# Cross-attention with layer norm: output-weight turns and a value tile moved out of the prologue, and a re-ordered last unit

### What is the reference?

```python
# x (8, 224, 512), ctx (8, 750, 512), 16 heads of 32, all float32
q = heads(x @ Wq.T + bq); k = heads(ctx @ Wk.T + bk); v = heads(ctx @ Wv.T + bv)
att = softmax(q @ k.T / sqrt(32))
out = x + (merge(att @ v) @ Wo.T + bo)
out = (out - mean(out)) / sqrt(var(out) + 1e-5) * gamma + beta
```

### Which lines change?

In the prologue, the turns of output-weight tiles 1, 2 and 3 and value tile 2 are taken out and put into batch 0 at steps 9, 18, 20 and 1. Wo is loaded in two halves, the second into the buffer of `y`. SyncE loads the next context ahead of unit 0's stack, and unit 1's first stack is filled by DMAs that GpSimd issues. In the last batch, the gamma products of the batch before go behind the last row maximum, and their beta additions and stores follow. In the tail, three of unit 30's six attends go ahead of the turn of the last maxima. VectorE adds two heads by three additions each in place of a reduction. GpSimd adds the first four tiles of unit 31, in place of their matmuls with ones. Unit 31's scaling is done by halves of the queries, and GpSimd adds the last beta of half 0.

```diff
+    FIRST = {1: ("V", 2), 9: ("W", "o", 1), 18: ("W", "o", 2), 20: ("W", "o", 3)}
+    FIRST_ATTENDS = 3
+    SUMMED_TILES = 4
+    HALVES_STEP = 12
     TAIL = {NU - 3: {"copy": 0, ("invert", 0): 1, ("invert", 1): 2, "scale": 3, "high": 4, "low": 5},
-            NU - 2: {**{("attend", k): max(k, 1) for k in range(KT)}, "sum_keys": 5, ...
+            NU - 2: {**{("attend", k): max(k - FIRST_ATTENDS + 1, 0) for k in range(KT)}, "sum_keys": 5, ...
-            NU - 1: {"copy": 11, ("invert", 0): 12, ("invert", 1): 13, "scale": 14, "high": 15, "low": 16}}
+            NU - 1: {"copy": 11}}
-                ("W", "v", 2), ("W", "v", 3), ("K", 3, 0), ("W", "o", 0), ("V", 0), ("W", "o", 1), ("W", "o", 2), ("V", 1),
-                ("W", "o", 3), ("V", 2)]
+                ("W", "v", 1), ("Q", 1), ("W", "v", 2), ("W", "v", 3), ("K", 3, 0), ("W", "o", 0), ("V", 0), ("V", 1)]
-        found.update(OUTPUT if not known or b > 0 else {})
+        found.update(OUTPUT if not known or b > 0 else FIRST)
+        wo_in = (w_in[:, 3, 0:WO_HALF], y[:])
...
@@ SyncE: start
-            load_w("o", Wo)
+            load_wo_half(0)
+            sp.wait_ge(bias_turned, 1)
+            load_wo_half(1)
             sp.wait_ge(task_saved, prologue.index(("Q", 0)) + 1)
-            fill_stack(0)
             load_ctx(1, 0)
+            fill_stack(sp, 0, stacked[0])
             load_x(1)
...
-            sp.wait_ge(task_saved, prologue.index(("Q", 1)) + 1)
-            fill_stack(1)
             load_resid(0)
@@ SyncE: each batch
+                if b == LAST:
+                    sp.wait_ge(task_saved, after(("O", 1)))
+                    load_resid(b)
                 if has_output(b):
                     for q in range(2):
                         store_half(q)
...
@@ TensorE
                     if k == UNITS - 1:
-                        pe.wait_ge(attn_low_saved, UNITS * batch + UNITS)
+                        pe.wait_ge(attn_low_saved, UNITS * batch + UNITS + (q if batch == LAST else 0))
...
+            def sum_last():
+
+                u, g = NU - 1, UNITS - 1
+                for k in range(SUMMED_TILES, KT + 1):
+                    if k == KT:
+                        pe.wait_ge(first_tiles_added, SUMMED_TILES - 1)
                     for h in range(HG):
                         c = DK * h
+                        last = nc.tensor.matmul(ps_scores[c:c + DK, 0, BANK_COLS:BANK_COLS + NQ], ones[0:KP, :],
+                                                probsT[0:KP, g % 2, h, k, :] if k < KT else head_sums[0:KP, g % 2, h, :],
+                                                start=(k == SUMMED_TILES), stop=(k == KT), tile_position=(0, c))
+                last.then_inc(sums_ready, 1)
...
+                    if b == B and s == 0:
+                        for k in range(FIRST_ATTENDS):
+                            attend(NU - 2, (NU - 2) % UNITS, k, LAST, LAST % 2)
                     u = unit_before(b, g, 1)
                     if u is not None:
                         if s % UNIT == 0:
...
@@ VectorE
+                        if batch == LAST:
+                            dve.wait_ge(stored, 2 * DMA * LAST)
                     nc.vector.scalar_tensor_tensor(y[0:QP, q], bank[0:QP, :], 1.0 / (WSCALE * WSCALE), resid[0:QP, q],
...
             def sum_head(u, g, h):
                 dve.wait_ge(probs_ready, PIECES * u + 3 * h + 3)
-                nc.vector.tensor_reduce(head_sums[0:KP, g % 2, h, :], probsT[0:KP, g % 2, h].rearrange("p k q -> p q k"),
-                                        AX.X, ALU.add).then_inc(last_sums_ready, 1)
+                nc.vector.tensor_tensor(pairs, probsT[0:KP, g % 2, h, 0:3, :], probsT[0:KP, g % 2, h, 3:6, :],
+                                        ALU.add).then_inc(pairs_added, 1)
+                dve.wait_ge(pairs_added, n + 1)
+                nc.vector.tensor_tensor(head_sums[0:KP, g % 2, h, :], pairs[:, 0], pairs[:, 1], ALU.add).then_inc(two_added, 1)
+                dve.wait_ge(two_added, n + 1)
+                nc.vector.tensor_tensor(head_sums[0:KP, g % 2, h, :], head_sums[0:KP, g % 2, h, :], pairs[:, 2],
+                                        ALU.add).then_inc(last_sums_ready, 1)
+
+            def last_unit_by_halves():
...
+                invert_sums(u, 0)
+                scale_half(0)
+                invert_sums(u, 1)
+                low_half(0)
+                scale_half(1)
+                low_half(1)
...
-                    if has_output(b) and s in GAMMA_STEPS:
+                    if has_output(b) and b != LAST and s in GAMMA_STEPS:
                         dve.wait_ge(gamma_turned, 1)
                         times_gamma(GAMMA_STEPS.index(s), b - 1)
-                        if isinstance(b, int) and b == B:
-                            last_beta(GAMMA_STEPS.index(s), b - 1)
+                    if b == B and s == GAMMA_STEPS[1]:
+                        last_beta(1, b - 1)
+                    if b == B and s == 0:
+                        for q in range(2):
+                            times_gamma(q, LAST - 1)
@@ GpSimd
+            def add_first_tiles():
+
+                u, g = NU - 1, UNITS - 1
+                pool.wait_ge(sums_ready, u - 1)
+                for k in range(1, SUMMED_TILES):
+                    pool.wait_ge(probs_ready, PIECES * u + HG * (k // 2 + 1))
+                    if k > 1:
+                        pool.wait_ge(first_tiles_added, k - 1)
+                    nc.gpsimd.tensor_tensor(head_sums[0:KP, g % 2], probsT[0:KP, g % 2, :, 0, :] if k == 1 else head_sums[0:KP, g % 2],
+                                            probsT[0:KP, g % 2, :, k, :], ALU.add).then_inc(first_tiles_added, 1)
+
...
+            pool.wait_ge(task_saved, prologue.index(("Q", 1)) + 1)
+            fill_stack(pool, 1, stacked_by_pool)
             pool.wait_ge(rows_loaded, 3 * DMA)
...
+                        if b == B and s == 4:
+                            add_first_tiles()
+                            for q in range(2):
+                                plus_beta(q, LAST - 1)
```

More of the change, by code:

```diff
@@ L93, in build @@
     SPREAD_FROM = NU - UNITS
+    FIRST_ATTENDS = 3
+    SUMMED_TILES = 4
+    HALVES_STEP = 12
     TAIL = {NU - 3: {"copy": 0, ("invert", 0): 1, ("invert", 1): 2, "scale": 3, "high": 4, "low": 5},
-            NU - 2: {**{("attend", k): max(k, 1) for k in range(KT)}, "sum_keys": 5, "copy": 6, ("invert", 0): 7, ("invert", 1): 8,
+            NU - 2: {**{("attend", k): max(k - FIRST_ATTENDS + 1, 0) for k in range(KT)}, "sum_keys": 5, "copy": 6, ("invert", 0): 7, ("invert", 1): 8,
                      "scale": 9, "high": 10, "low": 10},
-            NU - 1: {"copy": 11, ("invert", 0): 12, ("invert", 1): 13, "scale": 14, "high": 15, "low": 16}}
+            NU - 1: {"copy": 11}}
     HIGH_STEP, LOW_STEP = STAGES["high"][1], STAGES["low"][1]
+    LAST_GAMMA_STEP = STEPS - 1
     GAMMA_STEPS = (3 * UNIT + 2, 3 * UNIT + 5)
@@ L104, in build @@
     SPLIT_KINDS = ("ctxT", "xT", "K", "Q", "W")
-    prologue = [("W", "k", 0)] + [("ctxT", i) for i in range(3)] + [("xT", 0), ("xT", 1), ("W", "k", 1), ("W", "k", 2), ("K", 0, 0),
[4 rows of a table removed]
+    prologue = [("W", "k", 0), ("ctxT", 0), ("ctxT", 1), ("ctxT", 2), ("xT", 0), ("xT", 1), ("W", "k", 1), ("W", "k", 2),
[3 rows of a table added]
     PRO = len(prologue)
@@ L161, in tasks_before @@
             return PRO + sum(len(tasks_of(i)) for i in range(b))
-        return PRO - len(OUTPUT) + (len(OWN) + len(NEXT) + len(OUTPUT)) * b
+        return PRO + len(FIRST) - len(OUTPUT) + (len(OWN) + len(NEXT) + len(OUTPUT)) * b
     def splits_before(b):
-        return len([t for t in prologue if t[0] in SPLIT_KINDS]) + len([t for t in {**OWN, **NEXT}.values() if t[0] in SPLIT_KINDS]) * b
+        found = prologue + ([] if isinstance(b, int) and b == 0 else list(FIRST.values()))
+        return len([t for t in found if t[0] in SPLIT_KINDS]) + len([t for t in {**OWN, **NEXT}.values() if t[0] in SPLIT_KINDS]) * b
     def inputs_of(t):
@@ L266, in build @@
         token_high_saved, token_low_saved, split_seen = sem("token_high_saved"), sem("token_low_saved"), sem("split_seen")
-        w_loaded = {w: [sem(f"w{w}{f}_loaded") for f in range(DT if w == "k" else 1)] for w in "qkvo"}
+        w_loaded = {w: [sem(f"w{w}{f}_loaded") for f in range(DT if w == "k" else 1)] for w in "qkv"}
+        wo_loaded = [sem(f"wo{i}_loaded") for i in range(2)]
         bias_loaded, rows_loaded, bias_turned = sem("bias_loaded"), sem("rows_loaded"), sem("bias_turned")
@@ L270, in build @@
         stacked = [[sem(f"stacked{g}_{h}") for h in range(HG)] for g in range(UNITS)]
+        stacked_by_pool = [sem(f"stacked_by_pool{h}") for h in range(HG)]
         stored = sem("stored")
@@ L399, in tokens_turned, with fill_stack @@
             return of[:, :, :, start:start + padded_rows(t)]
+        def fill_stack(eng, g, filled):
+            for h in range(HG):
+                rows_of_h = slice(DK * h, DK * h + DK)
```

(54 more changed lines are left out.)

39 lines of the change are left out of this document (25 added, 14 removed), and 4 rows, old and new, of the table prologue.

### What did one profiled run look like?

How to read it: one execution, slowest core, us unless ns; L and a number is a source line. 1 busy time by engine, 2 the same in 40 slices (tenths; PEclk the granted TensorE clock), 3 DMA queues, 4 the chain that set the end, 5 groups by cost and what they waited for, 6 DMA issues and landing times.

```text
span 642.0 us, 13640 instructions
## 1 busy us (share of the span) xinstructions
PE 617.8 (96%) x5217; PEld 422.1 (66%) x5217; DVE 480.1 (75%) x680; ACT 350.5 (55%) x673; POOL 453.5 (71%) x443
## 2 busy tenths in 40 slices
PE   9989999999999999999999999999999999999994
PEld 7756676766666667766666666666677666665542
DVE  4677677777887688776887678876888788765895
ACT  4524566565565456564665655654565656443661
POOL 9401686975878588785879858785887878866853
PEclk9999999999999999999999999999999999999998
DMA  9367633663256613754137631566136431330011
GB/s 298 127 180 166 148 85 73 125 149 67 63 112 140 147 42 89 162 138 107 28 87 162 146 77 47 128 148 143 35 89 165 99 66 40 96 91 21 2 50 37
DMA packets 96016, 67.02 MB, mean 104 GB/s; under 512 B 69892, under 2 KB 82192, under 8 KB 95952
## 3 DMA queue, kind: packets, MB, share of 16 engines
q1 hardware_dynamic: 95952, 66.16, 41.9%
HBM read 24.52 MB, written 3.67 MB: 44 GB/s over the span
## 4 chain that ended last, share of the span: by engine, by line
PE 81%; DVE 15%; issue 2%; ACT 1%; POOL 0%; POOLq 0%; DVEq 0%
PE ps_task L595 36%; PE ps_task L646 11%; PE ps_scores L606 11%; PE ps_scoresT L630 10%; DVE top L912 6%; PE ps_task L554 4%; PE ps_task L672 2%; PE ps_scores L595 2%; DVE attn_sums L919 2%; DVE attn_parts L934 2%; DVE y L881 1%; DVE stats L884 1%; DVE parts L869 1%; PE ps_scores L574 1%; PE ps_scores L658 1%
## 5 line engine op out<-in xcount | busy, mean ns | idle before, releaser
L793 ACT ACTIVATE probsT<-ps_scoresT 125x448 f32<-125x448 f32 x384 | 203.8, 545 | 200.6 <-PE ps_scoresT L630 198.9
L912 DVE TENSOR_REDUCE top<-ps_scores 112x1 f32<-112x750 f32 x256 | 235.4, 927 | 78.8 <-PE ps_scores L606 77.8
L1020 POOL TENSOR_TENSOR pair_sums<-probsT 125x672 f32<-125x672 f32 x122 | 198.5, 1627 | 111.0 <-ACT probsT L793 101.8
L630 PE MATMUL ps_scoresT<-stacks 100*125 100x224 f16 x768 | 134.8, 260 | 1.7 <-ACT probsT L793 1.1
L595 PE MATMUL ps_task<-wvT,ctxT 128*125 128x512 f16 x564 | 134.9, 379 | 0.9 <-DVE parts L869 0.9
L595 PE MATMUL ps_task<-ctxT,wkT 128*128 128x375 f16 x708 | 130.7, 323 | 0.1
L606 PE MATMUL ps_scores<-stacks 96*112 96x512 f16 (+1 forms) x512 | 126.2, 328 | 2.5 <-DVE top L912 2.5
L630 PEld LDWEIGHTS ps_scoresT<-stacks 100*125 100x125 f16 x768 | 93.6, 137 | 40.9 <-ACT probsT L793 6.4
L1025 POOL TENSOR_TENSOR head_sums<-pair_sums 125x224 f32<-125x224 f32 x122 | 88.8, 728 | 11.4
L595 PEld LDWEIGHTS ps_task<-wvT,ctxT 128*125 128x125 f16 x564 | 73.2, 136 | 33.7 <-DVE parts L869 1.1
L1028 POOL TENSOR_TENSOR head_sums<-head_sums,pair_sums 125x224 f32<-125x224 f32 x122 | 87.1, 714 | 9.6
(11 more groups left out here) (100 smaller groups left out, 524.1 us busy)
## 6 DMA issues: line engine op xcount, KB each, us to landing
stacks<-parts SPq DMA_DIRECT2D x256, 60.9 KB, 2.0
ctx_in<-in_ctx SPq DMA_DIRECT2D x8, 768.0 KB, 5.6
stacks<-parts SPq DMA_DIRECT2D x128, 46.9 KB, 2.0
resid<-in_x SPq DMA_DIRECT2D x8, 448.0 KB, 4.2
ctx_in<-in_ctx SPq DMA_DIRECT2D x7, 512.0 KB
out_y<-y SPq DMA_DIRECT2D x16, 224.0 KB, 2.4
x_in<-in_x SPq DMA_DIRECT2D x8, 256.0 KB, 3.1
stacks<-parts SPq DMA_DIRECT2D x128, 14.0 KB, 1.8
```

The costliest lines, as they stand in the source:

```text
L630: last = nc.tensor.matmul(ps_scoresT[0:KP, piece % 2, NQ * i:NQ * i + NQ], stacks[:, g, h, KP * k:KP * k + KP], stacks[:, g, h, Qc], start ...
L793: nc.scalar.activation(probsT[0:KP, g % 2, h, 2 * j:2 * j + 2, :].rearrange("p k q -> p (k q)"), ps_scoresT[0:KP, piece % 2, 0:2 * NQ], AC ...
L912: nc.vector.tensor_reduce(top[0:QP, g % 2, HG * q + h:HG * q + h + 1], ps_scores[0:QP, s % RING, 0:NK], AX.X, ALU.max).then_inc(top_ready, 1)
L1020: nc.gpsimd.tensor_tensor(pair_sums[0:KP], probsT[0:KP, g % 2, h, 0:3, :], probsT[0:KP, g % 2, h, 3:6, :], ALU.add).then_inc(pair_sums_rea ...
```

### How long did it take before?

| | |
|---|---|
| time, median of 3 runs | 644.46 us (643.81 to 645.33) |
| the profiled execution | 644.03 us |
| its span | 642.0 us |
| granted TensorE clock, mean | 0.996 |
| PE busy | 617.8 us (96%) |
| DVE busy | 480.1 us (75%) |
| POOL busy | 453.5 us (71%) |
| ACT busy | 350.5 us (55%) |
| chain that ended last | PE 81%, DVE 15%, issue 2%, ACT 1% |

### What did the forecast say?

TensorE was taken to bound the kernel nearly throughout (96% of the span). The start's 2.2 us and the last sums' 1.6 us made 3.8 us, giving 640.7 us, range 638.6 to 643.0.

### Faster or slower?

About level: a run takes 0.21% less time than it did.

The changed kernel takes 643.32 us (median of 20 runs, 642.75 to 643.92); the kernel before, timed beside it, 644.88 us (20 runs, 643.81 to 645.66). The ratio is 0.9979, with a 95% interval of 0.9972 to 0.9985: 1.6 us are gained, less than half of the 3.8 that were forecast.

What follows compares the result with a forecast made beforehand.

Steps and rivals of the forecast that it cites:

- The start: Prologue and batch 0: first scores about 3.9 us earlier; part of the moved work is paid again on TensorE, 2.2 us net.
- The turn of the last maxima: End, first part: turn at its old time despite gamma products moved, but with 1.0 us less attend work behind it.
- The last sums: End, second part: GpSimd's three additions, 6.4 us, end near 626 us; last sums come some 1.6 us earlier, not 2.2.
- The halves and the last norm: End, after the last sums: the halves change little, because eighteen projections run beside them.
- The rival of the forecast: GpSimd's late adds, betas and store wait cost 3 us, start work returns fully, fills hold unit two: 646 us; slower 0.04.

Runs made afterwards that it cites:

- the sums on TensorE: The whole change without GpSimd's three additions: TensorE sums all six tiles of unit 31 by matmuls with ones, after the last attend; 644.12 us, ratio 0.9989.
- the gammas later: The whole change with batch 6's two gamma products on VectorE behind unit 29's scaling instead of ahead of its reciprocals; 643.57 us, ratio 0.9983.

### Why was the prediction wrong?

The main cause of the outcome: the changes at the start gave the whole gain and more, and the new end took about half of it back, where the forecast had let the end gain 1.6 us. With the start's changes alone the kernel took 641.5 us, 3.2 below before (ratio 0.9949); with the end's changes alone 645.4, no faster than before (1.0008); with both 643.3. In the traces the end, from the saving of unit 30's maxima on, takes 38.0 us before and with the start's changes alone, and 39.3 with the new end, with the start's changes or without.

**The start: mechanism right, size right in the traces and too small in the times.** The forecast let the first scores begin 3.9 us earlier, because a value tile and three weight turns leave the prologue, and let 2.2 us of it last, since TensorE's idle time in batch 0 takes part of the moved work. The first scores began 2.9 us earlier in the trace, as they now wait for the copy of the last value tile out of their own PSUM bank (0.70 us). Of that, 1.8 us is left in the trace of the whole change and 2.1 in that of the start alone when the last batch ends; timed, the start alone is worth 3.2 us. The difference is mostly which executions were profiled: the span of before in its trace was 0.8 us below the median span of the 27 executions timed beside the start alone (642.0 against 642.8), and that of the start alone 0.15 above its own. GpSimd's fills cost nothing there, as forecast: it issued its 16 between 28.2 and 36.3 us.

**The turn of the last maxima: right, in part by luck.** The forecast was that taking two gamma products of 2.1 us from ahead of the last row maximum doesn't bring the turn forward, because three attends that wait for the copy of unit 29's attention stand ahead of it. The row maximum ended 5.5 us earlier than before, the turn 2.0, and the start gave about 1.8 of either. The 3.7 us that the new end gave the row maximum are the two gamma products and 1.5 us more: VectorE's low part of unit 28 took 0.44 us in place of 1.96. And the copy of unit 29, which the forecast held fixed, came 0.9 us earlier than the start alone explains; from its old place, with the 1.4 us that lay between copy and turn here, the turn would have come 0.7 us later than before (an estimate).

**The last sums: this step failed, and cost the most.** The forecast had the key sums of unit 31 end 1.6 us earlier, limited by three GpSimd additions of 2.1 us of which the last two follow the eighth exponential of that unit. The additions took 2.35, 2.1 and 2.1 us, as forecast, and the last two were on the chain. What failed is the time given to the eighth exponential. Additions that end near 626 us on the clock of before need it done by 621.7, 5.9 us behind the saving of the last maxima; it ended 7.6 us behind it, and before the change 7.7. It was placed by its inputs, without what stands ahead of it on ScalarE. That engine runs in order, and between the sixth and the seventh exponential stands the high part of unit 29 (the rounding of its scaled attention to float16), which needs a scaling that VectorE does only behind two head sums, two gamma products (1.40 us) and two reciprocals. VectorE's row maximum was early, but the queue behind it was longer, from 6.8 to 10.2 us up to the end of that scaling: by the gamma products, and by the head sums, 6.7 us of additions beside GpSimd's in place of 5.0 us of reductions. The seventh exponential started 6.6 us behind the saved maxima, against 6.7 before: the 1.0 us less of attends and 1.1 us less of sums on TensorE turned into its waiting, and GpSimd's additions, which had not been there before, were added behind it. So ScalarE's copy of unit 31's attention and sums, which waits for the last sums, came 0.4 us later behind the saved maxima than with the old end (12.67 against 12.22 us), not 1.6 earlier.

That the in-order wait on ScalarE holds the eighth exponential is shown: with the high part of unit 29 moved behind it, it ended 5.8 us behind the saved maxima, as the forecast needed, and GpSimd's additions ended 1.6 us earlier. That this is worth time isn't shown: the kernel became 0.8 us slower (644.1 us), because VectorE's low part was then held by the additions. Nor does an earlier turn help by itself: with the turn put ahead of the attends, the last maxima were saved 1.8 us earlier and the kernel became 2.2 us slower (645.6 us), but there GpSimd's first addition also stretched the gamma products from 1.40 to 3.28 us, and TensorE's clock fell to half. Reductions in place of VectorE's additions in the new end weren't run.

**The halves and the last norm: also failed.** The forecast took the halves as worth little and charged nothing for GpSimd beside VectorE. Unit 31's half scalings took 0.57 and 1.34 us beside GpSimd's additions of beta and bo; when GpSimd was done before, 0.28 and 0.27. The last gamma product took 1.63 us beside GpSimd's last beta, and 0.75 without. Together that is 1.0 us of the 1.3 by which the new end is longer in the traces: with GpSimd's work taken from there, the stretch from the copy to the first final residual sum shrank from 5.26 to 4.64 us and the rest from 9.71 to 9.30. Yet wherever that work was put it met VectorE again, and the kernel took 647.2 and 647.9 us.

The rival of the forecast, an end that costs 3 us through GpSimd's late additions and the wait for the stores, was right in its first half: the additions were on the chain. The wait for the stores wasn't on it; VectorE's last low part was. Its other half, a start that returns nothing, was wrong.

The Trainium skill, in "SBUF — State Buffer", section "SBUF: two separate sides", states that VectorE and GpSimd take one pair of ports by an exclusive lock, held for the whole instruction, that a VectorE operation with two inputs in SBUF takes part in it against a GpSimd operation that reads SBUF, and that the other "fully blocks". The traces agree: a scaling of 0.39 us (two inputs in SBUF) took 1.78 when it began inside an addition by GpSimd, and ended 0.25 us behind it, while reciprocals (one input) took the same 0.8 us each beside GpSimd as without it.

Open are: which single part of the new end would pay if it stood alone on the start's changes (moving the gammas behind the last row maximum, without the additions by GpSimd, wasn't run), and why executions of before scatter by 2.5 us (643.3 to 645.8) and those of the start alone by 0.9. Part of that scatter lies outside the profiler's records: the device time of before is 1.74 to 2.87 us longer than its span, that of every changed kernel 1.75 to 1.88.

### What carries over to other kernels?

An operation that becomes ready earlier is worth only what the in-order engine ahead of it allows: before counting a gain, write down for each engine of the stretch what stands in its queue ahead of the step, and whom that waits for. Work handed to GpSimd is not free for VectorE: count each VectorE operation with two SBUF inputs that can begin inside a GpSimd instruction as waiting until that instruction ends and then doing its own work, above all where its result feeds an engine that runs in order. For the same reason three additions in place of a reduction, which has one input, can be the longer way beside GpSimd. And a tail whose engines are close to equal can turn less work on TensorE into waiting and then into a lower clock.

### What did the runs show of the hardware?

A VectorE operation with two SBUF inputs that begins just behind a GpSimd addition does its work only when that has ended: the two gamma products, 1.40 us, took 3.23, 3.28 and 5.70 us in three orders of the same work, the longest across three additions by GpSimd, and each time ended 1.2 us behind the last of them. A scaling of 224 columns ended 0.25 us behind it, VectorE's addition of 672 columns 0.7. It holds the other way too: GpSimd's first addition of tiles took 2.35 us in place of 2.1 where the gammas had begun 1.0 us ahead of it.

Where both start within 0.2 us of each other, the recorded starts don't say who waits. GpSimd's addition began 0.02 us ahead of the gammas, and they waited; where they began 0.21 us behind an addition of bo, they waited too. But VectorE's low part of unit 28 began 0.10 us ahead of an addition by GpSimd in the kernel before and took 1.96 us, and began 0.21 us behind one in the whole change and took 0.44, while that addition took 2.12 in place of 1.62.

In the profiled executions TensorE's clock fell to half (0.50, 1.2 GHz) in the tail of every version in which TensorE was left waiting longer than in the whole change: after waits of 2.4 to 5.1 us in four of them, after 1.5 us amid other short ones with the sums on TensorE, and with the gammas later even after two waits of 0.84 and 0.45 us. In the whole change a wait of 1.1 us left it at 1.00. At half clock 24 attends of the tail took 2.1 to 2.5 us in place of 1.7.

GpSimd issued a DMA in 0.5 us, and SyncE in 0.6.
